# A two-layer decoder on 8 cores: the first experts' weights are loaded at the end of the front stage instead of between two chunks of an output projection

## Chip, cores and metric

The kernel runs on the 8 cores of one Trainium2 chip. Each core works on its own sequence of 256 tokens of width 128, with all weights read by each core for itself; nothing is exchanged. The metric is the device time in microseconds of the slowest core, as a median of several executions. Everything is in fp32.

## What is computed

Each core applies two decoder layers to `x` [256, 128] with a context `ctx` [256, 128]. Every sublayer's result is added to its input and normalised (layernorm after the sum).

```
# layer 0
q, k, v = x @ Wq, x @ Wk, x @ Wv        # each [256, 64, 64]: 64 heads of 64
q = relu(q) / 8 ; k = relu(k)
kv   = sum over heads of k (x) v        # per token a 64 x 64 product
out  = (q @ kv) / (q . k.sum(heads) + 1e-6)
x = LN(x + out.reshape(256, 4096) @ Wo + bo)
x = LN(x + cross_attention(x, ctx))     # 16 heads of 8
x = LN(x + moe(x))                      # 8 experts, 128 -> 256 -> 128, relu, top 2
# layer 1
x = LN(x + gated_delta_rule(x))         # causal scan, 4 heads
x = LN(x + prefix_attention(x, ctx))    # (elu(x Wq) + 1) * (kv + cumsum(kv)) / cumsum(k), k, v from ctx
x = LN(x + gated_moe(x))                # 8 experts + a shared one, silu(W1 x) * (W3 x)
```

The attention of layer 0 is by far the largest in weights: Wq, Wk, Wv and Wo are 2 MB each. W1 and W2 of the first mixture of experts are together 2 MB (`f_w`), the weights of the second 3840 KB (`g_w`).

## The kernel before

The program is written engine by engine. Each stage is a generator for each engine (F is the front, that is layer 0's attention; X keys and values of the cross attention; C0 and C1 cross attention and first experts of token tile 0 and 1; D, S0, S1 the delta rule; T0, T1 the rest of layer 1), and a list written out by hand, `ORDER`, says in which order their steps are interleaved on every engine. Engines meet through semaphores.

The front works through a list of uses of PSUM banks (`f_uses`): 16 of K's heads, then alternately `q` and `v` uses (8 each, 16 matmuls of PE at L387 in each, eight heads at a time), then `out` uses, the products per token of q and the kv state (L404), ten groups in all, then `wo` uses, 8 slots for each token tile (L418), and one `fold` for each tile (L423), whose result is added to x and normalised. PE adds one to the semaphore `front_filled` at the end of each use, so a wait on its count is a wait for a place in the front. A matmul in fp32 appears in the trace as several records, each with a weight load of its own.

All loads but one are issued by SP (SyncE), one after the other in program order, on one hardware queue: K's weights in 8 chunks (L1534), q's and v's in 4 (L1538), the small ones, and then the loads that have to wait for space. The buffer `wqkv_sb` is used again: `wo_sb` lies over the q and v weights, so each of the 4 chunks of Wo (1 MB, two DMAs of 512 KB at L1553, one for each half of the partitions) is issued once the q and v uses that read its space are through; `f_sb`, the first experts' weights, lies over the K weights, which are done with after 16 uses (`KU`). `g_sb` lies over `v_sb` and is loaded once both tiles have gone through the second norm.

PE waits for `wo_loaded{k}` ahead of slots 0, 2, 4 and 6 of tile 0 (L414), and for `f_loaded` ahead of the first expert of each tile (L722); the first matmul that reads `f_sb` is at L732. Nothing else waits for these loads.

Of the kernel before, what the change touches and what calls it, by code (L numbers as in the profile page):

```python
# [71 lines left out]
OUT_GROUPS = ((0, 5), (5, 7), (12, 6), (18, 7), (25, 7))  # L72
# [3 lines left out]
KU = HA // 4  # L76
# [91 lines left out]
def build(nc, x, xT_in, ctxT_in, small, w_qkv, w_o, f_w, g_w, out):  # L168
    uses = f_uses()
    with ExitStack() as stack:  # L170
# [7 lines left out]
        f_sb = wqkv_sb[:, 0, :].rearrange("p (w n) -> p w n", w=2)  # L178
# [14 lines left out]
        def tile(k):  # L193
            return slice(k * P, (k + 1) * P)
# [110 lines left out]
        sem = {n: stack.enter_context(nc.semaphore(n)) for n in once}  # L305
        tsem = {n: [stack.enter_context(nc.semaphore(f"{n}_{t}")) for t in range(NT)] for n in by_tile}

        def tokens(a):
            return a.rearrange("(t p) d -> p t d", p=P)

        def chained(eng, name):

            count = [0]

            def chain(ins):
                count[0] += 1
                ins.then_inc(sem[name], 1)
                eng.wait_ge(sem[name], count[0])
            return chain
# [4 lines left out]
        def table(name):  # L324

            if loaded[0] != name:
                nc.scalar.preload_act_table_set(name)  # L327
                loaded[0] = name
# [11 lines left out]
        def filled(use):  # L340

            return uses.index(use) + 1
# [217 lines left out]
        def x_pe(pe):  # L560
            pe.wait_ge(sem["middle_loaded"], 16)
            pe.wait_ge(sem["ctx_loaded"], 16)
            for g in range(HG):
                mm = nc.tensor.matmul(bb[1 + g // 2][:, (g % 2) * S:(g % 2 + 1) * S], c("x_wk")[:, tile(g)], ctxT[:, :],
                                      start=True, stop=True)
            mm.then_inc(sem["keys_psum"], 1)
            yield "keys"
            for t in range(NT):
                mm = nc.tensor.matmul(bb[3][:, tile(t)], ctxT[:, tile(t)], c("x_wv"), start=True, stop=True)
            mm.then_inc(sem["values_psum"], 1)  # L570
            yield "values"

        def p_pe(pe):
            pe.wait_ge(sem["xz_psum"], 2)
            nc.tensor.matmul(fb[0][:, 0:S], c("p_wk"), ctxT[:, :], start=True, stop=True)
            nc.tensor.matmul(fb[0][:, S:2 * S], c("p_wv"), ctxT[:, :], start=True, stop=True).then_inc(sem["pkv_psum"], 1)
            nc.tensor.matmul(bb[3][:, 0:P], c("d_wsoT")[:, 0:P], c("d_wtop"), start=True, stop=True)
            nc.tensor.matmul(bb[3][0:VD - P, P:2 * P], c("d_wsoT")[:, P:VD], c("d_wtop"), start=True,
                             stop=True).then_inc(sem["wd_psum"], 1)
            yield from STEPS["P"]  # L580
# [54 lines left out]
        def x_pool(gps):  # L635
            yield from STEPS["X"]
# [599 lines left out]
        def d_pool(gps):  # L1236
            yield "proj"
            yield "gates"
# [278 lines left out]
        def run(strands):  # L1517

            done = dict.fromkeys(strands, 0)
            for name, count in order():  # L1520
                for _ in range(count):
                    said, asked = next(strands[name]), STEPS[name[0]][done[name]]
                    assert said == asked, (name, done[name], said, asked)
                    done[name] += 1
            for name, steps in strands.items():
                assert next(steps, None) is None and done[name] == len(STEPS[name[0]]), name

        with nc.Block() as block:
            @block.sync
            def _(sp):  # L1530
                w3 = w_qkv.rearrange("p (w n) -> p w n", w=3)
                n = HA * HA // K_CHUNKS
                for k in range(K_CHUNKS):
                    sp.dma_start(wqkv_sb[:, 0, k * n:(k + 1) * n], w3[:, 0, k * n:(k + 1) * n]).then_inc(sem[f"wk_loaded{k}"], 16)  # L1534
                sp.dma_start(small_sb[:, 0:NFIRST], small[:, 0:NFIRST]).then_inc(sem["first_loaded"], 16)
                n = HA * HA // W_CHUNKS
                for k in range(W_CHUNKS):
                    sp.dma_start(wqkv_sb[:, 1:3, k * n:(k + 1) * n], w3[:, 1:3, k * n:(k + 1) * n]).then_inc(sem[f"qv_loaded{k}"], 16)  # L1538
                sp.dma_start(ctxT[:, :], ctxT_in[:, :]).then_inc(sem["ctx_loaded"], 16)
                sp.dma_start(small_sb[:, NFIRST:NMIDDLE], small[:, NFIRST:NMIDDLE]).then_inc(sem["middle_loaded"], 16)  # L1540
                sp.dma_start(x_in[:, :, :], tokens(x)).then_inc(sem["x_loaded"], 16)
                sp.dma_start(small_sb[:, NMIDDLE:], small[:, NMIDDLE:]).then_inc(sem["small_loaded"], 16)
                n = HA // 2 // W_CHUNKS
                by_part = wo_sb.rearrange("p (w j) n -> p w j n", w=2)
                wo_by_part = w_o.rearrange("p (w j n) -> p w j n", w=2, n=P)
                for k in range(W_CHUNKS):
                    if k == 2:
                        sp.wait_ge(sem["front_filled"], KU)
                        sp.dma_start(f_sb[:, :, :], f_w.rearrange("p (w n) -> p w n", w=2)).then_inc(sem["f_loaded"], 16)
                    last = 2 * (k + 1) - 1  # L1550
                    sp.wait_ge(sem["front_filled"], max(uses.index(("q", last)), uses.index(("v", last))) + 1)
                    for ch in range(2):
                        sp.dma_start(by_part[ch * HALF:(ch + 1) * HALF, :, k * n:(k + 1) * n, :],  # L1553
                                     wo_by_part[:, :, k * n:(k + 1) * n, :]).then_inc(sem[f"wo_loaded{k}"], 16)
                sp.wait_ge(sem["front_filled"], filled(("out", 1, *OUT_GROUPS[-1])))
                sp.wait_ge(tsem["normed"][0], 2)
                sp.wait_ge(tsem["normed"][1], 2)
                sp.dma_start(g_sb[:, :, :], g_w.rearrange("p (w n) -> p w n", w=3)).then_inc(sem["g_loaded"], 16)
                for t in range(NT):
                    sp.wait_ge(tsem["normed"][t], 6)  # L1560
                    sp.dma_start(out[tile(t), :], res[:, t, :]).then_inc(tsem["stored"][t], 16)
                for t in range(NT):
                    sp.wait_ge(tsem["stored"][t], 16)

            @block.tensor
            def _(pe):
                run({"F": f_pe(pe), "X": x_pe(pe), "P": p_pe(pe), "C0": c_pe(pe, 0), "C1": c_pe(pe, 1), "D": d_pe(pe), "S0": s_pe(pe, 0), "S1": s_pe(pe, 1),
                     "T0": t_pe(pe, 0), "T1": t_pe(pe, 1)})

            @block.scalar  # L1570
            def _(act):
                act.dma_start(x_inT[:, :], xT_in[:, :]).then_inc(sem["xT_loaded"], 16)
                table(EXP_SET)
                run({"F": f_act(act), "X": x_act(act), "P": p_act(act), "C0": c_act(act, 0), "C1": c_act(act, 1), "D": d_act(act), "S0": s_act(act, 0), "S1": s_act(act, 1),
                     "T0": t_act(act, 0), "T1": t_act(act, 1)})

            @block.vector
            def _(dve):
                chain = chained(dve, "dve_chain")
                nc.vector.memset(mhalf[:, :], -0.5)  # L1580
                nc.vector.memset(one[:, :], 1.0)
                nc.vector.memset(l2_eps[:, :], L2_EPS)
                nc.vector.memset(rep8[:, :, :], BIG)
                nc.vector.memset(v_sb[:, :, HA:], 1.0)
                chain(nc.vector.memset(vpad[:, :, :, :, :], 0.0))
                chain(nc.vector.memset(vpad[:, :, :, :, DX:DX + 1], 1.0))
                nc.vector.memset(nmax[:, :, :, :], 0.0)
                run({"F": f_dve(dve, chain), "X": x_dve(dve, chain), "P": p_dve(dve, chain), "C0": c_dve(dve, chain, 0), "C1": c_dve(dve, chain, 1),
                     "D": d_dve(dve, chain), "S0": s_dve(dve, chain, 0), "S1": s_dve(dve, chain, 1), "T0": t_dve(dve, chain, 0), "T1": t_dve(dve, chain, 1)})

            @block.gpsimd
            def _(gps):
                run({"F": f_pool(gps), "X": x_pool(gps), "P": p_pool(gps), "C0": c_pool(gps, 0), "C1": c_pool(gps, 1), "D": d_pool(gps), "S0": s_pool(gps, 0), "S1": s_pool(gps, 1),
                     "T0": t_pool(gps, 0), "T1": t_pool(gps, 1)})
# [92 lines left out]
```

## Time and profile before

| | |
|---|---|
| time of 3 runs | 267.95 us median, 267.75 to 269.39 |
| the profiled execution | 268.72 us |
| its slowest core | core 4, span 267.2 us |
| spans of all cores | 262.0 to 267.2 us |
| busy on core 4: PE / DVE / ACT / POOL | 204.2 / 132.7 / 83.7 / 33.1 us |
| read from HBM per core | 19.45 MB |

The profile is of one execution, on its slowest core. Its time is 1.5 us over the span, which runs from the first to the last instruction of a core. PE is TensorE's matmuls and PEld its weight loads, which overlap them. "Issue" as the end of an idle time means that the engine waited for nothing that the profile shows. The granted clock is the share of full speed that TensorE was given: 1.0 is 2.4 GHz, 0.5 is 1.2 GHz. DMA queue q1 carries what SP issues, the queues of kind instruction carry code of the engines.

### The profile page before, as it was taken

How to read it: one execution, taken by the hardware profiler on the slowest of the kernel's cores; microseconds unless marked ns; L12 is line 12 of the kernel's file. 1: busy time of each engine (PE TensorE's matmuls, PEld its weight loads, DVE VectorE, ACT ScalarE, POOL GpSimd, SP SyncE). 2: the span in 40 equal slices, each digit the busy share in tenths (PEclk: the TensorE clock that was granted, in tenths of full speed). 3: DMA queues.
4: the chain of work that ended last, by engine and by line, in shares of the span. 5: the costliest groups of instructions: out<-in, count | busy, mean ns of one | idle time of the engine just before them, and what ended most of it. 6: DMA issues, size and time to landing. Idle time of an engine off the chain costs nothing.

```text
span 267.2 us, 7724 instructions; the slowest of 8 cores (262.0 to 267.2 us)
## 1 busy us (share of the span) xinstructions
PE 204.2 (76%) x3004; PEld 176.4 (66%) x3004; DVE 132.7 (50%) x362; ACT 83.7 (31%) x202; POOL 33.1 (12%) x45
## 2 busy tenths in 40 slices
PE   2998998934778895877999349598968579775991
PEld 1887998824667773765897235387856468675990
DVE  3683333240426446342465477863563455555473
ACT  1001222311210000426654055722120146846550
POOL 0000010020323001000000112453120200010000
PEclk9999999995999998699999675989995559979798
DMA  6999999992000000000068100000000000000000
GB/s 153 306 305 261 337 189 247 279 204 59 2 5 2 5 2 0 4 4 2 0 216 301 75 0 0 4 1 6 2 0 2 0 1 2 0 1 1 2 0 22
DMA packets 4995, 20.08 MB, mean 75 GB/s; under 512 B 480, under 2 KB 1376, under 8 KB 4576
## 3 DMA queue, kind: packets, MB, share of 16 engines
q1 hardware_dynamic: 4816, 19.45, 26.1%
q8 instruction: 25, 0.41, 0.7%
q10 hardware_dynamic: 144, 0.13, 0.1%
q14 instruction: 10, 0.08, 0.1%
HBM read 19.45 MB, written 0.13 MB: 73 GB/s over the span
## 4 chain that ended last, share of the span: by engine, by line
PE 56%; DVE 18%; issue 13%; ACT 6%; POOL 2%; DMA 1%; DVEq 1%; POOLq 0%; ACTq 0%
PE front L387 11%; PE front L378 6%; PE back L1320 5%; PE front L418 4%; PE front L404 2%; DVE nmax L829 2%; ACT L327 2%; PE back L1009 2%; PE back L732 1%; PE back L750 1%; DMA x_inT<-in_xT 1%; PE front L1338 1%; DVE q_sb L1464 1%; DVE res L944 1%; PE back L1338 1%
## 5 line engine op out<-in xcount | busy, mean ns | idle before, releaser
L387 PE MATMUL front<-x_inT,wqkv_sb 128*64 128x128 f32 x512 | 29.4, 274 | 1.9 <-DVE ksum L482 1.0
L387 PEld LDWEIGHTS front<-x_inT,wqkv_sb 128*64 128x64 f32 x512 | 28.0, 137 | 3.6 <-issue 3.1
L1320 PE MATMUL back<-xT,v_sb 128*128 128x128 f32 x120 | 21.0, 324 | 1.9 <-DVE q_sb L1464 1.1
L437 ACT ACTIVATE v_sb<-front 128x1024 f32<-128x1024 f32 x8 | 8.4, 1051 | 41.2 <-PE front L387 41.2
L544 POOL TENSOR_TENSOR mv<-mv,mhalf 128x1 f32<-128x1 f32 x12 | 6.6, 548 | 114.0 <-DVE mv L540 114.0
L1320 PEld LDWEIGHTS back<-xT,v_sb 128*128 128x128 f32 x120 | 18.5, 230 | 3.1 <-issue 2.5
L404 PE MATMUL front<-v_sb,q_sb 64*64 64x66 f32 x512 | 11.5, 240 | 11.3 <-issue 8.1
L378 PE MATMUL front<-x_inT,wqkv_sb 128*128 128x256 f32 x64 | 15.9, 415 | 5.2 <-DMA x_inT<-in_xT 5.2
L487 DVE SCALAR_TENSOR_TENSOR q_sb<-front,ksum 128x1024 f32<-128x1024 f32 x8 | 9.8, 1224 | 20.2 <-PE front L387 20.2
L404 PEld LDWEIGHTS front<-v_sb,q_sb 64*64 64x64 f32 x512 | 10.5, 153 | 12.5 <-issue 12.5
L378 PEld LDWEIGHTS front<-x_inT,wqkv_sb 128*128 128x128 f32 x64 | 13.4, 212 | 7.3 <-issue 5.2
L327 ACT ACT_TABLE_LOAD x10 | 12.8, 1283 | 1.7 <-PEq L1676 1.5
L1464 DVE SCALAR_TENSOR_TENSOR q_sb<-back,small_sb,q_sb 128x128 f32<-128x128 f32 x30 | 9.1, 345 | 7.1 <-PE back L1320 4.3
L1384 ACT ACTIVATE q_sb<-back,small_sb 128x128 f32<-128x128 f32 x30 | 9.4, 363 | 9.6 <-PE back L1320 9.6
L477 DVE SCALAR_TENSOR_TENSOR f_h<-front,f_h 128x512 f32<-128x512 f32 x15 | 10.4, 692 | 3.9 <-PE front L378 3.7
L1338 PE MATMUL front<-v_sb,q_sb 128*128 128x128 f32 x40 | 6.9, 299 | 4.2 <-ACT q_sb L1401 4.2
L418 PE MATMUL front<-wqkv_sb,o_sb 64*64 64x128 f32 x256 | 8.8, 271 | 1.3 <-issue 0.7
L1260 POOL TENSOR_TENSOR wqkv_sb<-wqkv_sb,small_sb 128x256 f32<-128x256 f32 x12 | 8.6, 731 | 9.2 <-PE front L1009 4.2
L445 ACT ACTIVATE f_h<-front 128x660 f32<-128x660 f32 (+1 forms) x4 | 3.1, 776 | 18.7 <-PE front L404 18.7
L1338 PEld LDWEIGHTS front<-v_sb,q_sb 128*128 128x128 f32 x40 | 5.7, 205 | 4.9 <-issue 4.7
L418 PEld LDWEIGHTS front<-wqkv_sb,o_sb 64*64 64x64 f32 x256 | 7.3, 133 | 2.0 <-issue 1.9
L1401 ACT ACTIVATE q_sb<-q_sb 128x256 f32<-128x256 f32 x20 | 8.1, 412 | 1.5 <-DVE q_sb L1464 1.5
(353 smaller groups left out, 419.7 us busy)
## 6 DMA issues: line engine op xcount, KB each, us to landing
wqkv_sb<-in_w_qkv SPq DMA_DIRECT2D x4, 1024.0 KB, 15.6
wqkv_sb<-in_w_o SPq DMA_DIRECT2D x8, 512.0 KB, 11.2
v_sb<-in_g_w SPq DMA_DIRECT2D x1, 3840.0 KB, 15.6
wqkv_sb<-in_w_qkv SPq DMA_DIRECT2D x8, 256.0 KB, 6.6
wqkv_sb<-in_f_w SPq DMA_DIRECT2D x1, 2048.0 KB, 21.3
small_sb<-in_small SPq DMA_DIRECT2D x1, 1519.0 KB, 27.6
small_sb<-in_small SPq DMA_DIRECT2D x1, 836.0 KB, 22.9
x_inT<-in_xT ACTq DMA_DIRECT2D x1, 128.0 KB, 3.9
```

The source lines that it names most:

```text
L327: nc.scalar.preload_act_table_set(name)
L378: mm = nc.tensor.matmul(fb[m % 4][:, k * S:(k + 1) * S], wqkv_sb[:, 0, (2 * m + k) * P:(2 * m + k + 1) * P], x_inT[:, :], start=True, stop ...
L387: mm = nc.tensor.matmul(double[half * HALF:(half + 1) * HALF, i // 4, (i % 4) * P:(i % 4 + 1) * P], wqkv_sb[:, w, (8 * m + i) * HA:(8 * m ...
L404: mm = nc.tensor.matmul(double[ch * HALF:(ch + 1) * HALF, h, k * VW:(k + 1) * VW], q_sb[rows, u, :], v_sb[rows, u, :], start=True, stop=True)
L418: mm = nc.tensor.matmul(double[jh * HALF:(jh + 1) * HALF, ch, 0:D], outs[t][rows, jh * (HA // 2) + j, :], wo_sb[rows, jh * (HA // 2) + j, ...
L477: ins = nc.vector.scalar_tensor_tensor(acc, bank[:, :], 0.0, acc, ALU.max, ALU.add)
L487: ins = nc.vector.scalar_tensor_tensor(q_sb[:, :, 8 * m:8 * m + 8], double[:, :, :].rearrange("p b (i u) -> p u (b i)", u=P), 0.0, ksum[:, ...
L1260: nc.gpsimd.tensor_tensor(d_Bm[:, t, l % 2], d_L[:, t], c("levels")[:, half(l)].unsqueeze(1).to_broadcast([P, HD, HALF]), ALU.mult).then_i ...
L1320: mm = nc.tensor.matmul(hidden_bank(t, e, w)[:, tile(kf)], g_sb[:, w, a:a + P], xT[:, tile(t)], start=True, stop=True)
L1338: mm = nc.tensor.matmul(bank[2 + place[0]][:, tile(place[1])], hs[:, t, j % 2, kf, :], g_sb[:, 2, a:a + P], start=(kf == 0 and j <= E), st ...
L1384: ins = nc.scalar.activation(h1s[:, t, e % 2, kf, :], hidden_bank(t, e, 0)[:, tile(kf)], ACT.Identity, bias=b1[:, n:n + 1])
L1464: ins = nc.vector.scalar_tensor_tensor(h1s[:, t, e % 2, kf, :], hidden_bank(t, e, 1)[:, tile(kf)], b3[:, n:n + 1], h1s[:, t, e % 2, kf, :] ...
```

## The change

SP asked for `f_w` between the Wo chunks 1 and 2, as soon as the K uses were through. Now it asks for all four Wo chunks first, then waits for the last fold of the front, and asks for `f_w` then. The wait for the last `out` group of tile 1, which stood ahead of `g_w`, is replaced by that wait for the fold, a later one. The instructions of the other engines are the same.

```diff
                 for k in range(W_CHUNKS):
-                    if k == 2:
-                        sp.wait_ge(sem["front_filled"], KU)
-                        sp.dma_start(f_sb[:, :, :], f_w.rearrange("p (w n) -> p w n", w=2)).then_inc(sem["f_loaded"], 16)
                     last = 2 * (k + 1) - 1
                     sp.wait_ge(sem["front_filled"], max(uses.index(("q", last)), uses.index(("v", last))) + 1)
                     for ch in range(2):
                         sp.dma_start(by_part[ch * HALF:(ch + 1) * HALF, :, k * n:(k + 1) * n, :],
                                      wo_by_part[:, :, k * n:(k + 1) * n, :]).then_inc(sem[f"wo_loaded{k}"], 16)
-                sp.wait_ge(sem["front_filled"], filled(("out", 1, *OUT_GROUPS[-1])))
+                sp.wait_ge(sem["front_filled"], filled(("fold", 1)))
+                sp.dma_start(f_sb[:, :, :], f_w.rearrange("p (w n) -> p w n", w=2)).then_inc(sem["f_loaded"], 16)
                 sp.wait_ge(tsem["normed"][0], 2)
                 sp.wait_ge(tsem["normed"][1], 2)
                 sp.dma_start(g_sb[:, :, :], g_w.rearrange("p (w n) -> p w n", w=3)).then_inc(sem["g_loaded"], 16)
```

## Rows read from the trace of the kernel before

**Rows 1.** Spans of the cores, with their mean granted TensorE clock.
```profile
core 4: 267.2 us, clock 0.887
```

**Rows 2.** The chain that ended last, 44 to 76 us: start, us, what.
```profile
57.37 6.64 issue
```

**Rows 3.** PE's instructions, 44 to 76 us: start, us busy, line; idle before in brackets.
```profile
45.42 7.14 PE L387 MATMUL front<-x_inT,wqkv_sb 128*64 128x128 f32 x123 [0.76 <-issue]
52.75 0.71 PE L387 MATMUL front<-x_inT,wqkv_sb 128*64 128x128 f32 x9 [0.19 <-issue]
54.93 1.64 PE L404 MATMUL front<-v_sb,q_sb 64*64 64x66 f32 x96 [1.48 <-DVE q_sb L487]
56.84 0.53 PE L404 MATMUL front<-v_sb,q_sb 64*64 64x66 f32 x19 [0.27 <-ACT f_h L445]
64.01 3.48 PE L404 MATMUL front<-v_sb,q_sb 64*64 64x66 f32 x126 [6.64 <-issue]
...
74.54 0.43 PE L418 MATMUL front<-wqkv_sb,o_sb 64*64 64x128 f32 x3 [0.72 <-issue]
```

**Rows 4.** DMA queues of the page: packets, MB, share of 16 engines.
```profile
q8 instruction: 25, 0.41, 0.7%
```

**Rows 5.** DMA of core 4, 52 to 61.2 us.
```profile
DMA packets 477, 1.77 MB, mean 192 GB/s; under 512 B 57, under 2 KB 57, under 8 KB 473
...
q1 hardware_dynamic: 477, 1.77, 98.4%
```

**Rows 6.** DMA queues of core 4, 61.2 to 62.6 us.
```profile
q1 hardware_dynamic: 33, 0.11, 26.9%
q8 instruction: 1, 0.02, 5.7%
```

**Rows 7.** SP's instructions: start, us, line, operation, count.
```profile
30.71 8.28 SPq L1553 DMA_DIRECT2D wqkv_sb<-in_w_o  x4
39.09 0.54 SPq L1549 DMA_DIRECT2D wqkv_sb<-in_f_w  x1
45.94 8.77 SPq L1553 DMA_DIRECT2D wqkv_sb<-in_w_o  x4
```

**Rows 8.** DMAs issued in 53 to 55 us: count, KB each, median us to landing.
```profile
wqkv_sb<-in_w_o SPq DMA_DIRECT2D x2, 512.0 KB, 9.8
```

**Rows 9.** Core 2, 38.8 to 39.9 us: queues and DMAs issued.
```profile
q8 instruction: 1, 0.02, 5.5%
...
wqkv_sb<-in_w_o SPq DMA_DIRECT2D x2, 512.0 KB, 7.1
```

**Rows 10.** DMA queues of core 4, 75.8 to 77.2 us.
```profile
q8 instruction: 1, 0.02, 5.8%
```

**Rows 11.** DMA of core 4, 43.9 to 50.2 us.
```profile
DMA packets 154, 1.85 MB, mean 294 GB/s; under 512 B 17, under 2 KB 17, under 8 KB 49
```

**Rows 12.** DMA queues of core 4, 50.2 to 51.4 us.
```profile
q8 instruction: 1, 0.02, 5.6%
```

**Rows 13.** DMA queues of core 4, 42.5 to 44 us.
```profile
q8 instruction: 1, 0.02, 5.4%
```

**Rows 14.** Busy us of each engine, 60 to 70 us, then clock, DMA share, GB/s.
```profile
60.00:70.00 10.00, 5.17 (x147) 4.89 (x147) 2.40 (x8) 0.83 (x1) 2.28 (x1) 0.66 0.17 43
```

**Rows 15.** DMA issues of the page: count, KB each, us to landing.
```profile
v_sb<-in_g_w SPq DMA_DIRECT2D x1, 3840.0 KB, 15.6
...
wqkv_sb<-in_f_w SPq DMA_DIRECT2D x1, 2048.0 KB, 21.3
```

**Rows 16.** PE's instructions, 97 to 130 us.
```profile
99.56 0.44 PE L423 MATMUL front<-osum,small_sb 128*64 128x128 f32 x4 [0.66 <-ACT osum L449]
...
127.56 0.69 PE L732 MATMUL back<-xT,wqkv_sb 128*128 128x128 f32 x4
```

**Rows 17.** DMA queues of core 4, 109 to 110.5 us.
```profile
q8 instruction: 1, 0.02, 6.0%
```

**Rows 18.** DMA queues of core 4, 116.4 to 117.9 us.
```profile
q8 instruction: 1, 0.02, 5.3%
```

## Prediction, made before the changed kernel was run

> **What bounds the kernel now.** I read the spans of the cores first: core 4 sets the time with 267.2 us [rows 1]. The profiled execution took 268.72 us, so 1.5 us lie around its span; the median of the runs shown is 267.95. All cores run the same program on the same weights, so a step that saves n us on core 4 is taken to save n us on the others, and n off the time; I work in core 4's span and subtract from the median.
>
> Then the chain that ended last, in the stretch around the moved transfer, because the share of issue in the whole chain is large and I want to know where it sits. Its longest piece that is nobody's work is there: 6.64 us of "issue" from 57.37 us, inside the products of q and the kv state (L404), [rows 2], after 19 of the 48 matmul records of one bank use [rows 3]. No semaphore is waited for in the middle of such a use, so it is no wait for data. PE's own timeline tells what it is. Between two idle times that end on "issue" PE runs 9 + 96 + 19 = 124 matmul records, and in the next stretch 126 [rows 3]; each has its weight load, so that is about 250 instructions, 256 with the waits. Queue q8, of kind instruction, carries 25 packets and 0.41 MB, 16 KB each [rows 4]: 64 bytes for each of 256 instructions. PE has run to the end of a block of code and the next is not there. From 52 to 61.2 us the DMA engines move 477 packets, all of them data (477 on q1), at 192 GB/s; the block's packet lies between 61.2 and 62.6 [rows 5, 6], and PE goes on at 64.01, 1.4 us after it.
>
> So the stall is a block of code behind data. What data? SP's timeline: wo chunks 0 and 1 (1 MB each, two DMAs) from 30.71, the experts' 2 MB at 39.09, chunks 2 and 3 at 45.94 to 54.71 [rows 7]. The DMAs of chunk 3 take 9.8 us to land [rows 8]; on core 2 two wo DMAs of the same 512 KB, issued when little was under way, take 7.1 [rows 9]. The 2 MB have pushed chunk 2 back, and chunk 2 chunk 3.
>
> **How a block of code queues.** Nothing in the trace says when it is asked for, so I bound it by a quiet one. A block of PE's begins at 74.54 [rows 3], and the packet for the next lies between 75.8 and 77.2, with no data in that stretch [rows 10]: 1.3 us after the start. The block that ran dry begins at 52.75, but PE is held from 53.46 to 54.93 by q_sb of VectorE, so the same 1.3 us of progress is reached near 55.5; a quiet packet would start between 55.5 and 56.2, I take 56. It starts at 61.2: 5.2 us late. Is it behind the 2 MB, or behind chunk 3? The packet of the block before starts after 50.2 [rows 12]; from 43.9 until then 154 packets move, 105 of them not under 8 KB, which are the 16 KB pieces of the 2 MB: 105 of 128 are gone, 82% [rows 11]. The one in front of that lies in 42.5 to 44 [rows 13], just as chunk 1 runs out and before the 2 MB can have gone. All three look like one rule: it waits for most of what was issued before it, not for what came after. By that rule the stall at 57 us is behind the rest of chunk 2 and all of chunk 3, whose last DMA is issued by 54.71, before the ask.
>
> The Trainium skill (DMA: Bandwidth & Descriptors, section Queues, rings and completion order) says that an engine takes turns between its queues packet by packet, and (Runtime: NRT & Kernel Launch, section Instruction fetch mechanics) that the cost of a 16 KiB boundary is "mostly hidden". By these a code packet would wait for a packet or two whatever is queued, and the moved 2 MB would be worth nothing to it; that is the second rival below. The row with 6.64 us [rows 2] speaks against them here.
>
> **The change part by part.**
> - Removed: the SP wait for the K uses (passed already) and one issue of 0.54 us [rows 7] at 39.09. SP waits for PE before every following chunk, so SP gains nothing. Zero.
> - Chunks 0 and 1 are ahead of the 2 MB today. Zero. The 0.76 us of idle before 45.42 [rows 3] belongs to the packet at 42.5 [rows 13], behind chunk 1: it stays.
> - The packet at 50.2 [rows 12] no longer has 2 MB in front of it. The 0.19 us idle before 52.75 [rows 3] goes: 0.2.
> - The stall. Without the 2 MB, chunk 2 (issued from 45.94) is moved before chunk 3 is issued, and chunk 3 alone is ahead of the block of code. Two readings. By landing: chunk 3 lands 2.7 us sooner (9.8 less 7.1) [rows 8, 9], and the packet comes up to 2.7 sooner. By rate: chunk 3's 1.05 MB starts to move about 1.8 us after 53.5, at 55.3; today's packet starts when 1.13 MB have gone since 55.3 (5.9 us at 192 GB/s [rows 5]) and 0.11 MB or little more is left [rows 6], about nine tenths, that of rows 11 with eight tenths; 82 to 90% of 1.05 MB at 192 to 230 GB/s is 3.7 to 4.9 us, so it starts at 59.0 to 60.2, 1.0 to 2.2 sooner. I take 1.8, nearer to the rate reading since it counts bytes; the ends are 1.0 and 2.7. PE then idles 4.8 us instead of 6.64, not zero.
> - The clock. PE is granted 0.66 in 60 to 70 [rows 14], that is 6.8 us at 1.2 GHz and the rest at 2.4, behind and in the idle time. L404 goes at 27.6 ns there (126 in 3.48 us) against 17.1 (96 in 1.64) [rows 3], so that block costs 1.2 us more. A shorter idle time gives back between 0 and 1.2; since PE still idles for nearly three quarters as long, I take 0.2.
> - Does the gain travel? Behind the stall PE feeds ScalarE, GpSimd and VectorE in turn and waits for them; nothing there is tied to a fixed time but the landings of chunk 3 (about 61 after the change, first needed at slot 6, after 80). What is late next is the block of code again, 0.72 us at 74.54 [rows 3]. It shifts along. Passed on whole.
> - Added: SP waits for the last fold (PE's L423, 99.56 to 100.0 [rows 16]) and issues 2 MB. Queued behind that wait on SP are only the waits for normed and the 3840 KB of g, asked for only when both tiles' second norm is done, long after fold 1: not delayed. Its landing has no row of its own. Alone like g, which needs 15.6 us for 3840 KB, it takes at best 8.3; today it takes 21.3 beside wo [rows 15]. So it lands between 108.4 and 121.4, and PE wants it at 127.56 [rows 16]: free by 6 to 19 us, I take 9.5 to land. Cost 0.
> - Blocks of code in that stretch: PE's next packet comes between 109 and 110.5 [rows 17], when the 2 MB, at best, have just been moved. The following packet is at 116.4 to 117.9 [rows 18], about 1.3 to 2 after its block starts, so that block starts near 115, and 110.4 + 1.4 leaves 3.1 us of slack. With 9.5 us to land the packet is late by under 1 us: 0.
>
> Sum: 0.2 + 1.8 + 0.2 = 2.2 us. 267.95 - 2.2 = 265.75, said as 265.8. Bounds of the same case: 1.0 + 0 + 0.2 = 1.2 gives 266.8; 0.2 + 2.7 + 1.2 = 4.1 gives 263.9.
>
> **The rivals.**
> - A: the block of code escapes the wo chunks too. Chunk 3 is issued 0.8 us before the ask, to engines that are then idle; if the packet gets in between, or behind the first half only, it starts at 56 to 57.5, PE idles 1.4 to 2.9 us instead of 6.64, and the clock holds for part of L404. 3.7 to 5.2, plus 0.5 to 1.1, plus 0.2: 261.4 to 263.5, at 262.4. For it: on core 2 a packet asked for just before chunk 1 moved came at once, in 38.8 to 39.9 [rows 9]. Against: the packet of [rows 13], asked for at about this distance to chunk 1, waited.
> - B: no gain. The wait is set by the 4 KB pieces of chunk 3 alone, or by something that is not data at all, and the 2 MB only happen to be there. The packet starts within 0.5 us of today; 267.95 - 0.4 is 267.5. For it: 192 GB/s in 52 to 61.2 [rows 5] says that chunk 3 by itself fills 5 of the 9 us.
> - C, slower: the 2 MB, now alone at 100 us, are slow, as today, and the packet of [rows 17] waits behind them. It decides once they still move 3.1 us after that ask, which is a landing above some 14 us after issue. At a landing of 18.5 us they move until 116.6, the packet is 7.6 us late, PE stalls 4.5 us in a stretch that is on the chain, and 4.5 - 2.2 = +2.3: 270.3.
> - The change does what it says, since nothing else on SP is in front of it; I give "not" no chance.
>
> **How the numbers follow.** Forecast 0.60 (265.8, own range 263.9 to 266.8), A 0.17 (262.4), B 0.17 (267.5), C 0.06 (270.3). The range takes in A's and B's values with their edges: 261.8 to 268.2, which leaves out C and a bit of each. The bound for a change that can be told is 1%, 2.7 us, here 265.3. Faster by more: all of A and 0.4 of the forecast's case, 0.17 + 0.24 = 0.41. Slower by more needs 270.6: half of C and a little of unforeseen, 0.04. Within 1%: 0.55.
>
> **What would show it.** SP's timeline with chunks 2 and 3 unchanged in distance to PE's last L387, and the 2 MB right behind L423. Chunk 3 landing in about 7 us. No code packet before 59 us, one by 60; the issue idle in L404 at 4.8 us (A: under 3; B: over 6). The 2 MB landed by 110, no idle before L732 for DMA, and PE's packet near 107 to 109 with no issue idle behind it. The forecast is wrong if the stall keeps its length, if it vanishes, or if the clock in 60 to 70 stays or returns by itself in a way that makes the rest of the span differ.

## Result, and the profile of the changed kernel

The ratio to the kernel before on the same chip is 0.9846 (95% interval 0.9803 to 0.9888). On 267.95 us that is 4.1 us saved, 263.8 us; the forecast was 2.2 saved, 265.8. Ratios, medians and ranges leave out executions with a die at a lower granted clock or over 1.5% above their kernel's fastest, and so 7 of the 13 of the changed kernel with both dies at the usual clock, in which only one or two cores were late; the median of the 13 is 266.05 us, 3.4 below 269.44, the median of all 16 executions of before.

The spans of the cores after, span and mean granted clock:

```profile
core 4: 258.6 us, clock 0.908
core 5: 266.5 us, clock 0.893
...
die 0 (median of its cores): 259.6 us, clock 0.900
die 1 (median of its cores): 260.2 us, clock 0.900
```

Before they lay between 262.0 and 267.2, with 265.8 and 266.7 for the dies. So a typical core has won 6 us, core 4 even 8.6 [rows 1], and the slowest core, which sets the time, 0.7 in this execution.

PE of core 4 of the changed kernel, 38 to 76 us; the columns are those of [rows 3]:

```profile
37.79 14.75 PE L387 MATMUL front<-x_inT,wqkv_sb 128*64 128x128 f32 x262
54.02 1.64 PE L404 MATMUL front<-v_sb,q_sb 64*64 64x66 f32 x96 [1.48 <-DVE q_sb L487]
55.93 0.93 PE L404 MATMUL front<-v_sb,q_sb 64*64 64x66 f32 x48 [0.27 <-ACT f_h L445]
58.12 1.05 PE L404 MATMUL front<-v_sb,q_sb 64*64 64x66 f32 x56 [1.26 <-DVE o_sb L499]
59.57 0.82 PE L404 MATMUL front<-v_sb,q_sb 64*64 64x66 f32 x41 [0.40 <-ACT f_h L445]
61.76 0.46 PE L404 MATMUL front<-v_sb,q_sb 64*64 64x66 f32 x15 [1.37 <-issue]
...
67.75 0.43 PE L418 MATMUL front<-wqkv_sb,o_sb 64*64 64x128 f32 x3 [0.72 <-issue]
```

The idle time of 6.64 us behind 19 records of L404 is gone: the 48 records run through, and PE waits for VectorE and ScalarE only. The block of code after it is late, by 1.37 us. Before, it was late too, by 0.82:

```profile
68.31 0.46 PE L404 MATMUL front<-v_sb,q_sb 64*64 64x66 f32 x15 [0.82 <-issue]
```

The record that stood at 74.54 [rows 3] is at 67.75, 6.8 us sooner.

Its DMA queues in 44 to 45.5 us, where the code packet of [rows 12] is now, and in 51.5 to 53.5, where that of [rows 6] is:

```profile
q1 hardware_dynamic: 50, 0.15, 47.3%
q8 instruction: 1, 0.02, 5.5%
```
```profile
q1 hardware_dynamic: 18, 0.03, 6.8%
q8 instruction: 1, 0.02, 4.1%
```

The first has moved from after 50.2 to before 45.5, the second from after 61.2 to before 53.5. SP's issues on the same core (start, us, line, operation, count), and the DMA issue of the 2 MB (KB, us to landing):

```profile
31.29 22.51 SPq L1550 DMA_DIRECT2D wqkv_sb<-in_w_o  x8
93.06 0.34 SPq L1553 DMA_DIRECT2D wqkv_sb<-in_f_w  x1
```
```profile
wqkv_sb<-in_f_w SPq DMA_DIRECT2D x1, 2048.0 KB, 8.4
```

The last two of the eight, chunk 3, start at 52.6 and 53.2, a little ahead of those of before [rows 8], as PE is. The clock of 0.66 in 60 to 70 us [rows 14] has become 1.00 (busy us of PE, PEld, DVE, ACT, POOL, then clock, DMA share, GB/s):

```profile
60.00:70.00 10.00, 7.58 (x255) 6.64 (x250) 3.89 (x11) 2.29 (x5) 4.27 (x2) 1.00 0.01 3
```

The 2 MB at their new place, PE of core 4 again, last fold and first expert:

```profile
92.54 0.44 PE L423 MATMUL front<-osum,small_sb 128*64 128x128 f32 x4 [0.66 <-ACT osum L449]
...
120.26 0.69 PE L732 MATMUL back<-xT,wqkv_sb 128*128 128x128 f32 x4
```

From fold to expert 27.72 us, against 28.00 before [rows 16], and no idle time for the load.

Core 5, the slowest, around 40 us:

```profile
41.88 16.11 PE L387 MATMUL front<-x_inT,wqkv_sb 128*64 128x128 f32 x256 [2.39 <-issue]
59.47 1.64 PE L404 MATMUL front<-v_sb,q_sb 64*64 64x66 f32 x96 [1.48 <-DVE q_sb L487]
```

It waited 2.39 us for a block of code ahead of anything that the change touches, and then ran at a clock of 0.83 in 40 to 50 us: L404 starts 5.45 us later than on core 4. It looks like the same kind of wait one load earlier; no experiment moved chunk 0. Chunk 0 was issued from 32.3; no code packet moved between 30.5 and 38.6 us, one did in 38.6 to 39.6. On core 4, with chunk 0 from 31.29, it lay in 31.5 to 33.

### The profile page after: what moved, and what is told of

Same layout as the page of the kernel before. It is cut to its first block, busy times and chain, and to the rows that moved or that the text cites. A ratio compares the mean times of both kernels' runs of the same rounds, so it can differ in the third digit from the quotient of the medians.

```text
span 266.5 us, 7723 instructions; the slowest of 8 cores (256.6 to 266.5 us)
## 1 busy us (share of the span) xinstructions
PE 205.4 (77%) x3004; PEld 177.4 (67%) x3004; DVE 132.7 (50%) x362; ACT 83.7 (31%) x202; POOL 33.1 (12%) x45
## 4 chain that ended last, share of the span: by engine, by line
PE 56%; DVE 18%; issue 11%; ACT 7%; POOL 3%; DMA 2%; DVEq 1%; POOLq 0%; ACTq 0%
PE front L387 12%; PE front L378 6%; PE back L1320 5%; PE front L418 3%; DVE nmax L829 2%; ACT L327 2%; DMA x_inT<-in_xT 2%; PE back L1009 2%; POOL o_sb L527 2%; PE back L732 1%; PE back L750 1%; PE front L1338 1%; PE front L404 1%; DVE q_sb L1464 1%; ACT f_h L445 1%
## 5 line engine op out<-in xcount | busy, mean ns | idle before, releaser
L387 PE MATMUL front<-x_inT,wqkv_sb 128*64 128x128 f32 x512 | 30.9, 283 | 3.3 <-issue 2.4
L387 PEld LDWEIGHTS front<-x_inT,wqkv_sb 128*64 128x64 f32 x512 | 29.7, 143 | 4.8 <-issue 4.4
L378 PE MATMUL front<-x_inT,wqkv_sb 128*128 128x256 f32 x64 | 16.9, 433 | 5.8 <-DMA x_inT<-in_xT 5.8
L378 PEld LDWEIGHTS front<-x_inT,wqkv_sb 128*128 128x128 f32 x64 | 14.0, 221 | 8.3 <-issue 5.8
L404 PE MATMUL front<-v_sb,q_sb 64*64 64x66 f32 x512 | 10.3, 221 | 6.3 <-DVE q_sb L487 1.5
L404 PEld LDWEIGHTS front<-v_sb,q_sb 64*64 64x64 f32 x512 | 9.1, 133 | 7.6 <-issue 7.6
L418 PE MATMUL front<-wqkv_sb,q_sb 64*64 64x128 f32 x256 | 7.9, 272 | 0.4 <-DVE res L503 0.4
```

Source lines behind the costliest of these rows:

```text
L378: mm = nc.tensor.matmul(fb[m % 4][:, k * S:(k + 1) * S], wqkv_sb[:, 0, (2 * m + k) * P:(2 * m + k + 1) * P], x_inT[:, :], start=True, stop ...
L387: mm = nc.tensor.matmul(double[half * HALF:(half + 1) * HALF, i // 4, (i % 4) * P:(i % 4 + 1) * P], wqkv_sb[:, w, (8 * m + i) * HA:(8 * m ...
L404: mm = nc.tensor.matmul(double[ch * HALF:(ch + 1) * HALF, h, k * VW:(k + 1) * VW], q_sb[rows, u, :], v_sb[rows, u, :], start=True, stop=True)
L418: mm = nc.tensor.matmul(double[jh * HALF:(jh + 1) * HALF, ch, 0:D], outs[t][rows, jh * (HA // 2) + j, :], wo_sb[rows, jh * (HA // 2) + j, ...
```

## Experiments

Below, "the packet" is the 16 KB of PE code whose lateness makes the idle time in L404 (PE's instruction block that begins behind the 19 records), "the packet before" the one in front of it [rows 12], "the next" that of the block behind. Their starts are read off core by core from the trace, and so are ranges of idle times over the cores: those run from the start of the last matmul record to that of the next, 0.1 to 0.3 us more than the numbers in brackets (6.85 for the 6.64 of [rows 3]). Ratios are to the kernel before on the same chip.

**The changed kernel, run again twice.**

> The changed kernel once more, beside the others on one chip. Theory 1 (a block of PE's code waits for the data that was issued before it was asked for, and the block that ran dry in L404 is asked for near 51 us, before chunk 3 is issued): ratio 0.985 to the kernel before, no issue idle inside the uses of L404 that start at 54, one of 1.4 to 3 us at 60 to 62. The theory of the prediction (asked for near 55.5, behind chunk 3) would have 4.8 us of idle there.

> The changed kernel again on the chip of the two others, for the comparison: ratio 0.98 to 0.987, median core near 260.5 us, the slowest core 3 to 6 us above it, with an idle of 5 to 6 us at 55 to 61 us on a core or none.

Ratios 0.9791 (0.9662 to 0.9921), from two executions only (263.44 and 267.38 us), and 0.9888 (0.9845 to 0.9930). The idle time of before is not gone for good: it is back on core 2 of the first (5.7 us) and on cores 1, 2, 3 and 6 of the second (5.8 to 6.9 us), where I had expected it on one core or none. Cores 1 and 7 of the second, PE:

```profile
56.62 0.53 PE L404 MATMUL front<-v_sb,q_sb 64*64 64x66 f32 x19 [0.27 <-ACT f_h L445]
63.79 4.47 PE L404 MATMUL front<-v_sb,q_sb 64*64 64x66 f32 x141 [6.64 <-issue]
```
```profile
55.92 0.93 PE L404 MATMUL front<-v_sb,q_sb 64*64 64x66 f32 x48 [0.27 <-ACT f_h L445]
```

On core 1 SP issues chunk 3 at this time, and the queues in 54 to 61.1 us and in 61.1 to 62.5 are:

```profile
53.32 1.17 SPq L1550 DMA_DIRECT2D wqkv_sb<-in_w_o  x2
```
```profile
q1 hardware_dynamic: 284, 1.04, 66.6%
...
q8 instruction: 1, 0.02, 5.1%
q1 hardware_dynamic: 4, 0.00, 1.1%
```

On core 7, with the queues in 51.5 to 53 us:

```profile
52.61 1.17 SPq L1550 DMA_DIRECT2D wqkv_sb<-in_w_o  x2
```
```profile
q1 hardware_dynamic: 19, 0.03, 9.8%
q8 instruction: 1, 0.02, 5.1%
```

On core 1 the whole of chunk 3, 1.04 MB, goes first, and the packet after it; on core 7 the packet starts at 51.98, before chunk 3 is issued. The same program, two orders. What differs ahead of it is the packet before: it began 4.6 us ahead of PE's next block on core 1 and 5.1 on core 7.

**Chunk 3 kept out of the way, in the kernel before.**

```diff
                     sp.wait_ge(sem["front_filled"], max(...) + 1)
+                    if k == 3:
+                        sp.wait_ge(sem["front_filled"], filled(("out", 0, 12, 6)))
```

> The kernel before with one thing moved: wo chunk 3 is issued only after the third out use, that is behind the stall. Theory 1: the stall at 57 us stays as long as it is (5.5 to 6.6 us), because the block was asked for before chunk 3 was issued; the 1 MB then meets the next blocks of code and costs 1 to 4 us more, ratio 1.00 to 1.015. Theory of the prediction (chunk 3 is most of what the block waits for): the stall shrinks by about 4 us, ratio 0.985 to 1.0.

Ratio 0.9945 (0.9882 to 1.0007). Core 4's PE, and its queues in 57.6 to 59 us:

```profile
60.79 1.51 PE L404 MATMUL front<-v_sb,q_sb 64*64 64x66 f32 x85 [1.96 <-issue]
```
```profile
q1 hardware_dynamic: 43, 0.14, 43.0%
q8 instruction: 1, 0.02, 5.7%
```

The idle time is 1.7 to 3.8 us on the eight cores instead of 5.8 to 6.9. The packet comes at 56.9 to 59.3, as chunk 2 runs out, though the 2 MB are where they were. Theory 1 had the idle time stay, and is wrong for the kernel before: what stood in front of the packet there was for the most part chunk 3, as the prediction had it.

**Chunks 2 and 3 kept out of the way** (the same with `k >= 2`).

> The kernel before with wo chunks 2 and 3 both issued after the third out use; the 2 MB of the experts stay where they were. It tells whether the block waits for the 2 MB themselves or for chunk 2, which they push back. Theory 1 (the queue in front of it as a sum): only the rest of the 2 MB is in front, the packet starts near 52 to 53 and the stall at 57 is gone; the two chunks are issued near 58 and stall a later block by 4 to 8 us, so the ratio is 0.99 to 1.01. Rival (the 2 MB alone hold it up, by one slow DMA engine that works on their pieces until 57 us): the stall stays at over 3 us.

Ratio 1.0070 (1.0016 to 1.0125), a little slower. PE of core 4, and its queues in 56 to 57.5 us:

```profile
58.76 1.84 PE L404 MATMUL front<-v_sb,q_sb 64*64 64x66 f32 x85 [0.88 <-issue]
...
74.81 0.47 PE L418 MATMUL front<-wqkv_sb,o_sb 64*64 64x128 f32 x2 [5.93 <-issue]
```
```profile
DMA packets 1, 0.02 MB, mean 11 GB/s; under 512 B 0, under 2 KB 0, under 8 KB 0
...
q8 instruction: 1, 0.02, 3.9%
```

With nothing else moving the packet starts at 56.4 here, the quiet start of 56 that the prediction took from another place, and 0.88 us of idle time is left (0.3 to 1.6 on the eight cores); Theory 1 had expected it at 52 to 53. The two chunks, issued from 59.5, then stand in front of a later block, and PE idles 5.93 us ahead of 74.81. In front of that block they cost nearly what the stall of before did.

**The 2 MB right behind chunk 3** (changed kernel, SP waits for `("v", 7)` instead of the fold).

> The changed kernel with the 2 MB issued right behind chunk 3, near 55 us, instead of at the last fold. Theory 1: the block asked for near 51 is untouched, the next one, asked for near 56, waits for chunk 3 and the 2 MB: the idle at 60 to 62 us grows from 2 to 8 or 9 us, ratio 1.00 to 1.01 to the kernel before. Rival (only the 4 KB pieces of wo hold code up, the 16 KB pieces of the experts do not): the idle stays at 2 to 3 us and the ratio at 0.985 to 0.99.

Ratio 0.9991 (0.9931 to 1.0052): no gain. The packet went first on all cores but 2 and 6 (61.0 and 60.6 there, 6.3 us idle). The next was late on all; core 4:

```profile
63.52 0.72 PE L404 MATMUL front<-v_sb,q_sb 64*64 64x66 f32 x15 [3.54 <-issue]
```

3.8 to 4.9 us of idle time where the packet went first, 2.5 and 2.2 on cores 2 and 6, less than the 8 to 9 I expected, in part since PE spends 1.7 us of that block waiting for VectorE and ScalarE anyway. Taking the 2 MB from between the chunks to right behind them brings nothing; away from the stretch they do no harm.

**The 2 MB between chunks 2 and 3** (kernel before, `if k == 3`).

> The kernel before with the 2 MB behind chunk 2 instead of in front of it, asked for near 46.7. It tells what order a waiting code packet keeps. Theory (it waits for what was issued before it was asked for, and a block whose predecessor came early is asked for early, near 50): the packet of the block at 955 comes near 45 and the one of the block that ran dry starts at 57 to 59, when chunk 2 and the 2 MB are moved, ahead of chunk 3; idle 2.5 to 4.5 us. Rival (it gets in only when no data are left, whoever came first): it starts at 62 or later, idle over 7 us.

No ratio (one execution counts, 270.89 us; before 270.0 to 273.3). Core 0: SP, the queues in 56.3 to 58 us, and PE:

```profile
48.13 0.54 SPq L1549 DMA_DIRECT2D wqkv_sb<-in_f_w  x1
53.07 1.19 SPq L1553 DMA_DIRECT2D wqkv_sb<-in_w_o  x2
```
```profile
DMA packets 32, 0.52 MB, mean 308 GB/s; under 512 B 0, under 2 KB 0, under 8 KB 0
...
q1 hardware_dynamic: 31, 0.51, 96.2%
q8 instruction: 1, 0.02, 3.4%
```
```profile
58.87 1.51 PE L404 MATMUL front<-v_sb,q_sb 64*64 64x66 f32 x85 [1.96 <-issue]
...
67.52 0.72 PE L404 MATMUL front<-v_sb,q_sb 64*64 64x66 f32 x15 [5.95 <-issue]
```

In that window no packet is under 8 KB: the 31 of q1 are pieces of the 2 MB (16 KB each), chunk 3's being 4 KB. Chunk 3, issued at 53.07, had yet to move, and the packet, from 56.56, went ahead of it. But it went ahead of a part of the 2 MB too, issued at 48.13: 60 of their 128 pieces start behind it, the last at 61.1 (38 to 60 on the eight cores). So the order of asking is kept only roughly: the packet doesn't wait for what was asked for later, and waits for only a part of what was asked for sooner.

**Half of the 2 MB early, half at the fold** (changed kernel).

```diff
+                    if k == 2:
+                        sp.wait_ge(sem["front_filled"], KU)
+                        sp.dma_start(f_sb[:, 0, :], f_w...[:, 0, :]).then_inc(sem["f_loaded"], 16)
```

> The changed kernel with half of the experts' weights (1 MB) back between chunks 1 and 2, the other half at the last fold. Theory (a late packet makes the next one be asked for late, and then it falls behind chunk 3): the packet near 45 comes near 47 to 48 and the next is asked for too late, so that most cores lose the race: packet at 57 to 59, idle 4 to 5.5 us, ratio 0.99 to 0.997. Rival (the delay of one packet has no bearing on the next): packet at 52 to 53, no idle in L404 at 57, ratio 0.98 to 0.985.

No ratio (one execution counts, 271.77 us). The packet before starts at 49 to 53, later than I expected, and on cores 0, 1, 4, 5 and 7 the packet is behind chunk 3 with 4.7 to 5.8 us idle. A megabyte is enough to lose the order again.

**Chunk 3 as two pieces, each as soon as its space is free** (changed kernel).

> The changed kernel with wo chunk 3 in two pieces of 512 KB, each asked for as soon as its own q and v uses are through (near 49.5 and 52.6 us) instead of both at 52.6. If the idle of 1.4 to 3 us at 60 to 62 is the next block of code behind chunk 3, that block now has half of it in front: its packet comes at 57 to 58 instead of 59, the idle falls to 0 to 1.5 us, and the ratio to the kernel before is 0.975 to 0.985. Rival (the first piece gets in front of the block asked for near 51 and the race at 52 is lost more often): idle of 4 to 6 us at 57 on several cores, ratio 0.985 to 1.0.

No ratio (two executions count, 267.6 and 268.12 us; before 270.0 to 273.3). The packet starts at 53 to 55 on most cores and at 59 on cores 1 and 3; PE idles 0 to 1.6 us for it, but 4.1 on core 1, and 1.0 to 1.8 at the next block on all. Not told apart from the changed kernel.

**The 2 MB left out** (changed kernel; the load and PE's wait for it are gone, so the first experts compute with whatever lies in `f_sb`).

> The changed kernel without the 2 MB load and without PE's wait for it, so the first experts work on whatever lies there. It bounds what the load still costs at its new place. Theory (nothing: it lies where PE asks for no code and is there 20 us early): the same as the changed kernel, ratio 0.98 to 0.986 to the kernel before, last fold to first expert 30 to 31 us as with the load. Rival (it still costs something, in blocks of code or in the clock): 1 to 2 us faster than the changed kernel.

Ratio 0.9871 (0.9793 to 0.9950), within the changed kernel's own 0.979 to 0.989; an interval this wide, from three executions, would hide 1 or 2 us. Closer is the time from the last fold to the first expert: 26.6 to 29.5 us on the cores without the load (30 to 31 expected), 26.5 to 28.5 with it. No cost of the load shows there. The packet was behind chunk 3 on cores 1, 4 and 6 all the same.

**Changed kernel, chunk 3 held until the third `out` use** (the line of the second experiment added), **and until the second** (`("out", 0, 5, 7)`).

> The changed kernel with wo chunk 3 issued only after the third out use (near 58 us) instead of at 52.6. Theory (a code packet waits for what was issued before it was asked for; chunk 3 at 52.6 is a race with the block asked for near 51, lost by a core now and then for 5 to 6 us, and the block after that always waits for it): no core idles over 1.6 us in the uses of L404 before 58, the packet at 59 comes at 57 to 58, the idle of 1.4 to 3 us at 60 to 62 falls to under 0.8, and chunk 3 is moved by 64, before the next packet at 64 to 65. Median core 258 to 259.5 us, ratio to the kernel before 0.965 to 0.977, better than the changed kernel. Rival (the race is not with chunk 3): as the changed kernel, one core in eight with 5 to 6 us of idle, ratio 0.98 to 0.987.

> The same with chunk 3 after the second out use, near 56.5 us, where the next block of code is just about to be asked for. Theory: the packet of the block that starts at 1467 is safe, the one after it is a race again: on some cores it waits for chunk 3 until 61 to 62 and PE idles 3 to 5 us near 61, on others none; ratio 0.97 to 0.99. Rival (only the distance of chunk 3 to the use of its space matters): as the third out use.

The first: 0.9808 (0.9762 to 0.9854), against 0.9888 for the changed kernel on the same chip, the best version on it; the intervals just overlap, and I had expected 0.965 to 0.977. PE of core 7, and SP:

```profile
56.94 1.05 PE L404 MATMUL front<-v_sb,q_sb 64*64 64x66 f32 x56 [1.26 <-DVE o_sb L499]
58.38 1.05 PE L404 MATMUL front<-v_sb,q_sb 64*64 64x66 f32 x56 [0.40 <-ACT f_h L445]
```
```profile
55.77 1.88 SPq L1552 DMA_DIRECT2D wqkv_sb<-in_w_o  x2
```

The packet starts at 51.17 and the next at 56.34, as chunk 3 is being issued, and no idle time on issue is left on six cores; cores 0 and 3 keep 1.1 to 1.4 and then 2.71 us. Nowhere are there 5 us. The second: 0.9890 (0.9828 to 0.9951); one use earlier, chunk 3 is at an equal race with the next packet, and cores 1 and 7 lose it (3.81 and 5.45 us).

## Why the saving was larger than forecast

- *The stall is a block of code behind data, and chunk 3 the data in front.* Held: with chunk 3 held back it shrinks to 1.7 to 3.8 us, with both chunks held back to 0.3 to 1.6.
- *It waits for most of what was issued before it.* Held in part. On core 1 above the packet waited for all of chunk 3. In the kernel before, 22 to 136 pieces of 4 KB, by core, start behind the packet (44 on core 4; chunk 3 has 256), and up to 60 of the 128 of the 2 MB when these stood between chunks 2 and 3: from half to all. Nothing issued behind the ask was seen to hold a packet up.
- *The packet before: 0.2 us.* Here the prediction failed. I counted only the idle time of 0.19 us ahead of its block, and kept the next ask at 55.5 to 56, behind chunk 3. But without the 2 MB that packet came 4 to 6 us sooner on seven of the eight cores (44.9 instead of 50.3 on core 4), and the ask for the next one is sooner as well. Over 44 cores of six profiles (before, the changed kernel three times, the 2 MB left out, the 2 MB behind chunk 3; four cores with a clock near 0.8 are left out), by how long the packet before started ahead of PE's next block:

| lead, us | cores | packet ahead of chunk 3 | idle on issue |
|---|---|---|---|
| 2.4 to 4.9 | 14, all 8 of before among them | 0 | 5.5 to 6.9 |
| 5.1 to 5.3 | 7 | 3 | 0 or 5.8 to 6.3 |
| 5.4 to 7.4 | 23 | 23 | 0 |

 Chunk 3 is issued 0.8 us behind the start of that block in all of them. And where this packet was first, it never started sooner than 5.3 us after the one before; I read this as a late packet making the next ask late. The runs that hold chunk 3 back show it without a race. Where the packet before had led by 2.4 to 4.8 us (all cores with both chunks late, cores 0 and 3 with the third `out` use, core 7 with the second) the packet started 3.1 to 3.6 us behind the start of PE's block; where it had led by 5.2 to 7.2 (the 13 other cores of the last two) it started between 0.1 us ahead of it and 0.9 behind. So the start has two places, some 2 to 3 us apart, and chunk 3, issued 0.8 us behind the block's start, comes at the end of the first and ahead of the second. The term that I priced at 1.8 us (4.8 us of idle time left) measures, on core 4, where the order turns: 6.64 and 0.82 us of idle time on issue became 1.37, 6.1 less, of which 1.4 come back as waits for VectorE and ScalarE; 4.7 net. On a core where the order doesn't turn it is about nothing.
- *Rival A* (the block escapes chunk 3, 262.4 us) is thus near to what happened on 19 of the 24 cores in the three profiles of the changed kernel (8, 7 and 4), and by the signs that the prediction named the forecast's mechanism is wrong there, since the stall is gone. But A is not right either in how it comes about: it had the block asked for behind chunk 3's issue, the packet at 56 to 57.5 and 1.4 to 2.9 us of idle time left. On 16 of the 19 the packet started before chunk 3 was issued, on the other three within 1 us of it, and no idle time was left. I argued against it by the packet of [rows 13], one core's late packet, and gave it 0.17.
- *Whole gain, all cores alike.* Mis-sized too. Medians over the executions of each kernel that the ratios take:

| spans, us | typical (median) core | slowest core |
|---|---|---|
| before, on the two chips of the third row | 266.9, 266.4 | 269.5, 269.2 |
| changed | 259.7 (of 6) | 263.9 |
| changed, again (two chips) | 260.5, 261.5 | 263.9, 266.7 |
| and chunk 3 at the third `out` use | 261.3 | 263.3 |

 The typical core wins 5 to 7 us, about rival A's 5.5; the slowest wins 2.5 to 5.6, since with eight cores one often loses the order, there or at chunk 0. Too low a price on a core and no discount for the slowest partly made up for each other, and left 1.9 us. That the forecast comes this close is luck in that part.
- *The clock: 0.2.* Too low: on core 4 it is back to 1.00 from 0.66 [rows 14]. PE did 255 records in 60 to 70 us instead of 147, and was not idle long before. Between the start of L404 and the record at 67.75, 5.9 us are gone, and all PE's idle time there has fallen by 4.7 (9.0 to 4.4); the other 1.2 are faster matmuls. The 126 records that took 3.48 us [rows 3] take 2.27 (29 of the 48, then 56 and 41), again 1.2. So the term is 1.2 us on core 4, the upper end of its range.
- *The 0.76 us before 45.42 stay.* They are gone on core 4; its packet came at 38.9 instead of 42.6. On other cores before it came at 38.8 to 45.2, so this may be chance of that core.
- *The gain travels.* Held: 6.8 us at 67.75, 7.0 at the fold, 7.3 at the first expert; 1.3 us more by the end, with a mean clock of 0.908 for 0.887, have no cause that I could name.
- *The load at the fold is free.* Held: 8.4 us to land (forecast 9.5), no wait of PE, and leaving it out makes the way from fold to expert no shorter. Rival C is out; so is rival B, since the packet moved.

What stays open: what exactly makes the hardware ask for a block, and so why, of 7 cores with nearly the same lead, 3 went one way and 4 the other.

## What to carry over

Look at when blocks of PE's code are fetched as at any other load in the queue: a transfer issued just before such an ask can cost most of its length if PE is in short instructions (here 5.5 to 6.9 us for 1 MB), and one late block can make the next ask late, so the place of a transfer matters two blocks back. Put a load where PE asks for nothing, and hold back one that isn't needed yet until the code for the fast stretch is in. Where a gain depends on which of two requests 1 us apart is first, count on the slowest of eight cores to lose it.

## What the hardware showed

- A 16 KB code packet waited for 1 MB that was issued before it (packet after 61.1, chunk 3's 284 packets in front), and on another core started before chunk 3 was issued. The Trainium skill (DMA: Bandwidth & Descriptors, section Queues, rings and completion order) has an engine take turns between its queues packet by packet. With the profile's packets of 4 KB the code would have been through after one or two of them, which these runs don't show. But the section's packet holds some 9 to 17 descriptors, and if each of the 284 is one descriptor, that is about 18 on each of 16 engines (my estimate), a packet or two; so these runs don't decide on the rule, and what the prediction drew from it holds for small packets only.
- Even with the engines idle around it (one packet in 1.5 us) a block in a stretch of short matmuls cost 0.88 us of idle time, as did [rows 3] with 0.72; where it was asked for early enough nothing was seen, for both blocks on six cores of the version with chunk 3 at the third `out` use, for the first of them on 19 of 24 cores of the changed kernel. "Mostly hidden" (the Trainium skill, Runtime: NRT & Kernel Launch, section Instruction fetch mechanics) fits only these.
- The same order of requests comes out differently from core to core and run to run in one program: 0 of 8, 1 of 8 and 4 of 8 cores lost it.
